# The last stage's ranking of experts placed one expert later on VectorE

## The chip, the cores and the metric

The program runs on all 8 cores of one Trainium2 chip. Every core runs the same program on its own 256 tokens, and the cores send nothing to each other. The metric is the device time of the slowest core, in microseconds (us).

## The reference, cut to what matters

The network has four blocks in a row, each wrapped as `x = x + layernorm(block(layernorm(x)))`. The change touches the fourth, a mixture of 8 experts on 2048 tokens (256 for each core), with hidden size 256 and an inner size of 512:

```python
probs = softmax(x @ router_w.T)
w = _top_p_weights(probs, TOP_P)          # 0.9
out = zeros_like(x)
for e in range(n_exp):                    # 8
    g = silu(x @ gate_w[e].T)
    u = x @ up_w[e].T
    y = g * u @ down_w[e].T
    out = out + y * w[:, e:e + 1]
```

`_top_p_weights` ranks a token's 8 probabilities and keeps those whose running sum, in falling order, is at most 0.9 (and the first that exceeds it). So every expert's result `y` can be computed before the ranking is known; the weights `w` are needed only where `y` is scaled and added.

## The kernel before, in words

The fourth stage is `top_p_ffn`. Experts are counted from 0 here and in all that follows, so the third expert is `e = 2`. Each engine runs a list of instructions in the order in which they are written; engines meet only at semaphores. There is no scheduler: the order is the order of the code.

Products keep nearly float32 accuracy by splitting each operand into a high part (a copy rounded to float32r) and a low part (the rest), and by multiplying in three passes (`three_pass`, L83 to L85).

**TensorE** runs `up(e)` and `down(e)`: `up(0)`, the router's logits, then for `e = 1..7` `up(e)` followed by `down(e - 1)`, and at the end `last_down()`. `up(e)` makes the gate and up products of an expert in two pairs of inner blocks, `mp = 0, 1`; pairs are numbered through as `n = 2 * e + mp`. In each pair the gate products come first, 12 matmuls, then the up products, 12 matmuls; so `up(e)` has 48 matmuls and `down(e)` 24. Gate results go to `g_bank[mp]`, up results to `u_bank[mp]`. Before writing `u_bank[mp]` again TensorE waits until pair `n - 2` has been multiplied by VectorE (`s_h`). `down(e)` writes its two token tiles to `y_bank[e % 2]`, so experts 0, 2, 4 and 6 share one pair of banks, and experts 1, 3, 5 and 7 the other.

**ScalarE** takes `silu` of a gate result (L472), makes the high part `h_hi` of the product (L477), and behind an expert's two pairs splits off the high parts of the up weights of `e + 2` (four pieces) and of the down weights of `e + 1` (two pieces), both L338.

**GpSimd** makes the low parts of the gate and up weights of every expert (L342, four pieces of 128x512).

**VectorE** makes the product `h` of a pair (L571) and its low part `h_lo` (L574); behind an expert's two pairs it scales and adds the result of the expert before (`add_expert(e - 1)`, L544 for expert 0, L547 for the others, one instruction for each of two token tiles) and makes the low parts of the down weights of `e + 1` (`split_down_lo`, L342, two pieces). In the shadow of expert 1 it also does the routing: `route(0)`, three small steps, behind the first pair, and `route(1)`, the ranking, behind the second: 11 instructions, of which L524, the seven of L526 and L529 are TENSOR_TENSOR operations on the 8x8 table of comparisons of each token. `route(1)` ends by writing the weights `w`, which every `add_expert` reads.

The wait that ties TensorE's down products to the additions stands in `down(e)`:

```python
if e >= 2:
    pe.wait_ge(s_acc, NO * (e - 1))
```

`NO` is 2, and `s_acc` is raised by one with each added token tile. The queue of SyncE fetches the weights of experts 4 to 7 into the slot of the expert that is done: expert `e`'s fetch waits until `down(e - 4)` is complete.

Of the kernel before, what the change touches and what calls it, by code (L numbers as in the profile page):

```python
# [345 lines left out]
def top_p_ffn(nc, block, x, ident, half, entry, weights, w_dram, out_dram, s_out):  # L346
    with ExitStack() as ctx:
# [58 lines left out]
        def last_piece(i):  # L406

            return (E4 * PAIRS - 1) % 2, i, slice(i * OWN, (i + 1) * OWN)

        UP, DOWN = len(UP_PIECES), len(DOWN_PIECES)  # L410
        PAIRS = M4 // 2

        @block.sync
        def _(sp):
            for e in range(weights.slots, E4):

                sp.wait_ge(s_y, NO * (e - weights.slots + 1))
                sp.dma_start(weights.staged[:, e % weights.slots, :], w_dram[e]).then_inc(weights.landed[e], 16)
            for i in range(NO):
                sp.wait_ge(addn.s_x, i + 1)  # L420
                sp.dma_start(out_dram[:, i, :], x[:, PRE + i, :]).then_inc(s_out, 16)
            sp.wait_ge(s_out, 16 * NO)
# [67 lines left out]
        @block.vector  # L490
        def _(dve):
            tally = Tally(dve)

            def step(ins):
                tally(ins, s_step)
                tally.settle(s_step)

            dve.wait_ge(s_rws, 1)
            dve.tensor_tensor(rw_lo[:, :, :], rw[:, :, :], rw_hi[:, :, :], ALU.subtract).then_inc(s_rws, 1)
            for k in range(KH):  # L500
                prep.take_lo(dve, k, turned[k])

            def subtract_max():
                dve.wait_ge(s_lgT, 1)
                dve.tensor_copy(lgT[:, :], lg_bank[0:E4, 0:OWN]).then_inc(s_lgc, 1)
                dve.wait_ge(s_lg, 1)
                step(dve.tensor_copy(p[:, :, :], lg_bank[:, 0:NO * E4].rearrange("p (t e) -> p t e", e=E4)))
                step(dve.tensor_reduce(row[:, :, 0], p[:, :, :], AX.X, ALU.max))
                dve.tensor_tensor(p[:, :, :], p[:, :, :], row[:, :, :].broadcast_to([P, NO, E4]), ALU.subtract)\
                   .then_inc(s_ms, 1)  # L510


            pj = p[:, :, :].unsqueeze(2).broadcast_to([P, NO, E4, E4])
            pe_ = p[:, :, :].unsqueeze(3).broadcast_to([P, NO, E4, E4])

            def route(part):
                if part == 0:
                    dve.wait_ge(s_exp, 1)
                    step(dve.tensor_reduce(row[:, :, 0], p[:, :, :], AX.X, ALU.add))
                    step(dve.reciprocal(row[:, :, 0], row[:, :, 0]))  # L520
                    step(dve.tensor_tensor(p[:, :, :], p[:, :, :], row[:, :, :].broadcast_to([P, NO, E4]), ALU.mult))
                if part == 1:

                    step(dve.tensor_tensor(pair[:, :, :, :], pj, pe_, ALU.is_gt))  # L524
                    for e in range(1, E4):
                        ins = dve.tensor_tensor(pair[:, :, e, 0:e], p[:, :, 0:e],  # L526
                                                p[:, :, e:e + 1].broadcast_to([P, NO, e]), ALU.is_ge)
                    step(ins)
                    step(dve.tensor_tensor(pair[:, :, :, :], pair[:, :, :, :], pj, ALU.mult))  # L529
                    step(dve.tensor_reduce(w[:, :, :], pair[:, :, :, :], AX.X, ALU.add))  # L530

                    step(dve.scalar_tensor_tensor(w[:, :, :], w[:, :, :], TOP_P, p[:, :, :], ALU.is_le, ALU.mult))

            def split_down_lo(e):
                for q, cols in enumerate(DOWN_PIECES):
                    dve.wait_ge(s_down_hi, DOWN * (e - AHEAD4) + q + 1)
                    weights.split_lo(dve, e, cols).then_inc(s_down_lo, 1)

            def add_expert(e, tiles=range(NO)):
                for t in tiles:  # L540
                    dve.wait_ge(s_y, NO * e + t + 1)
                    y = y_bank[e % 2][t][:, 0:HID]
                    if e == 0:
                        dve.tensor_scalar(acc[:, t, :], y, w[:, t, 0:1], None, ALU.mult).then_inc(s_acc, 1)  # L544
                    else:
                        dve.wait_ge(s_acc, NO * (e - 1) + t + 1)
                        dve.scalar_tensor_tensor(acc[:, t, :], y, w[:, t, e:e + 1], acc[:, t, :], ALU.mult, ALU.add)\  # L547
                           .then_inc(s_acc, 1)

            for e in range(E4):  # L550
                for mp in range(PAIRS):
                    n = PAIRS * e + mp
                    if n == PAIRS * E4 - 1:
                        dve.wait_ge(s_hl, n - 1)
                        for i in range(2):
                            slot, i, half_ = last_piece(i)
                            dve.wait_ge(s_u, n + i + 1)
                            dve.wait_ge(s_last_silu, i + 1)
                            dve.tensor_tensor(h[:, slot, i, :], sg[:, slot, i, :], last_up[i][:, 0:OWN], ALU.mult)\
                                .then_inc(s_last_h, 1)  # L560
                        for i in range(2):
                            slot, i, half_ = last_piece(i)
                            dve.wait_ge(s_last_hh, i + 1)
                            dve.tensor_tensor(h_lo[:, e % 2, 2 * mp + i, :], h[:, slot, i, :],
                                              h_hi[:, e % 2, 2 * mp + i, :], ALU.subtract).then_inc(s_last_hl, 1)
                        continue
                    dve.wait_ge(s_u, n + 1)
                    dve.wait_ge(s_silu, n + 1)
                    if n >= 2:
                        dve.wait_ge(s_hl, n - 1)  # L570
                    dve.tensor_tensor(h[:, n % 2, :, :], sg[:, n % 2, :, :],  # L571
                                      u_bank[mp][:, :].rearrange("p (m n) -> p m n", m=2), ALU.mult).then_inc(s_h, 1)
                    dve.wait_ge(s_hh, n + 1)
                    dve.tensor_tensor(h_lo[:, e % 2, 2 * mp:2 * mp + 2, :], h[:, n % 2, :, :],  # L574
                                      h_hi[:, e % 2, 2 * mp:2 * mp + 2, :], ALU.subtract).then_inc(s_hl, 1)
                    if e == 1:
                        route(mp)
                if e == 0:
                    subtract_max()
                else:  # L580
                    add_expert(e - 1)
                if AHEAD4 <= e + 1 < E4:
                    split_down_lo(e + 1)
            for t in range(NO):
                add_expert(E4 - 1, [t])
                dve.wait_ge(s_acc, NO * (E4 - 1) + t + 1)
                addn.take_stats(dve, t, acc[:, t, :])
            for t in range(NO):
                dve.wait_ge(addn.norm.s_moments, t + 1)
                dve.tensor_scalar(acc[:, t, :], acc[:, t, :], addn.norm.moments[:, t, 0:1], None, ALU.subtract)\  # L590
                    .then_inc(s_centered, 1)
            for t in range(NO):
                dve.wait_ge(s_centered, t + 1)
                dve.wait_ge(addn.norm.s_rstd, t + 1)
                dve.scalar_tensor_tensor(x[:, PRE + t, :], acc[:, t, :], addn.norm.moments[:, t, 1:2],
                                         x[:, PRE + t, :], ALU.mult, ALU.add).then_inc(addn.s_x, 1)
# [1843 lines left out]
```

## Time and profile before

| what | value |
|---|---|
| median of 3 runs | 247.17 us (247.1 to 247.31) |
| the profiled execution's own time | 246.6 us |
| its span, slowest core (core 3) | 244.9 us |
| spans of all cores | 244.3 to 244.9 us |
| TensorE busy | 226.6 us, 93% of the span |
| VectorE busy | 171.1 us, 70% |
| ScalarE busy | 156.0 us, 64% |
| GpSimd busy | 138.0 us, 56% |

The span runs from the first to the last instruction of a core; the time of the execution also holds what lies around it, 1.7 us here. The fourth stage takes about the last 80 us of the span. Busy shares are means over the whole program, so the sections that follow look at the stage itself and at the order of its instructions.

### The profile page before, as it was taken

The numbers are of one execution on the slowest core, as the hardware profiler recorded it, in microseconds if no ns is written. First come the engines' busy times: TensorE is split into PE (matmuls) and PEld (weight loads), VectorE is DVE, ScalarE is ACT, GpSimd is POOL, SyncE is SP. The second block draws the span as 40 slices with busy tenths as digits, with TensorE's granted clock in tenths as the row PEclk, the third lists the DMA queues.
The fourth block names the chain that finished last, engine by engine and source line by source line (L and its number), as shares of the span: only waits on it lengthen the run. The fifth ranks groups of instructions, "written<-read, shape, count | busy, mean of one in ns | idle before, by whom it ended". The sixth has DMA issues, their size and how long they took to land.

```text
span 244.9 us, 4307 instructions; the slowest of 8 cores (244.3 to 244.9 us)
## 1 busy us (share of the span) xinstructions
PE 226.6 (93%) x1515; PEld 186.6 (76%) x1515; DVE 171.1 (70%) x364; ACT 156.0 (64%) x305; POOL 138.0 (56%) x176
## 2 busy tenths in 40 slices
PE   7899999998899999898897999899999699999992
PEld 7888878887475666676595554589999599999991
DVE  2887499997678888785376231672658875776785
ACT  7757787346457788865258987836766167458430
POOL 6146893556139767777922544766637175695402
PEclk9999999999999999999999999999999989999998
DMA  5998000000000000019992000000008524470001
GB/s 130 321 342 296 21 3 0 3 0 0 0 0 3 1 0 0 1 24 277 311 325 94 3 0 4 0 1 4 0 3 257 147 113 130 157 229 0 3 1 43
DMA packets 3333, 19.88 MB, mean 81 GB/s; under 512 B 1008, under 2 KB 1264, under 8 KB 2032
## 3 DMA queue, kind: packets, MB, share of 16 engines
q1 hardware_dynamic: 3312, 19.61, 25.3%
q8 instruction: 12, 0.20, 0.3%
q14 instruction: 9, 0.07, 0.1%
HBM read 19.34 MB, written 0.26 MB: 80 GB/s over the span
## 4 chain that ended last, share of the span: by engine, by line
PE 50%; DVE 23%; ACT 13%; issue 5%; POOL 5%; DMA 2%; SPq 0%; POOLq 0%; DVEq 0%; ACTq 0%
PE ffn_bank L83 8%; PE ffn_bank L84 7%; PE ffn_bank L85 7%; PE attn_bank L1230 3%; PE attn_bank L83 3%; PE attn_bank L1212 3%; ACT ffn_h_hi L1438 3%; DMA attn_staged<-w 2%; PE attn_bank L84 2%; PE attn_bank L85 2%; ACT ffn_relu L1424 2%; PE attn_bank L96 2%; DVE attn_y_lo L2179 2%; DVE ffn_pair L526 2%; DVE attn_el L2143 1%
## 5 line engine op out<-in xcount | busy, mean ns | idle before, releaser
L85 PE MATMUL ffn_bank<-ffn_xT_hi,all_w_lo 128*128 128x256 f32 (+2 forms) x136 | 39.6, 291 | 0.0
L342 POOL TENSOR_TENSOR all_w_lo<-all_w,third_w_hi 128x512 fp32r<-128x512 f32 x16 | 22.5, 1438 | 14.7 <-ACT third_w_hi L338 14.7
L342 POOL TENSOR_TENSOR all_w_lo<-all_w,ffn_w_hi 128x512 fp32r<-128x512 f32 x16 | 22.1, 1413 | 13.2 <-ACT ffn_w_hi L338 13.2
L477 ACT ACTIVATE ffn_h_hi<-ffn_h 128x512 fp32r<-128x512 f32 x15 | 9.5, 632 | 27.2 <-DVE ffn_h L571 27.2
L85 PEld LDWEIGHTS ffn_bank<-ffn_xT_hi,all_w_lo 128*128 128x128 f32 (+1 forms) x136 | 26.1, 192 | 0.5
L1387 POOL TENSOR_TENSOR ffn_h_lo<-ffn_h,ffn_h_hi 128x512 fp32r<-128x512 f32 x14 | 18.1, 1296 | 6.6 <-ACT ffn_h_hi L1438 6.6
L83 PE MATMUL ffn_bank<-ffn_xT_hi,ffn_w_hi 128*128 128x256 f32 x64 | 18.9, 296 | 2.3 <-DVE ffn_h L571 2.3
L982 POOL TENSOR_TENSOR attn_at<-attn_at,attn_tri 128x256 f32<-128x256 f32 (+1 forms) x12 | 10.9, 916 | 17.4 <-ACT attn_at L1041 17.4
L84 PE MATMUL ffn_bank<-ffn_xT_lo,ffn_w_hi 128*128 128x256 f32 x64 | 18.7, 292 | 0.0
L574 DVE TENSOR_TENSOR ffn_h_lo<-ffn_h,ffn_h_hi 128x512 fp32r<-128x512 f32 x15 | 11.1, 743 | 10.5 <-ACT ffn_h_hi L477 10.5
L83 PE MATMUL ffn_bank<-ffn_xT_hi,third_w_hi 128*128 128x256 f32 x64 | 18.0, 281 | 0.0
L84 PE MATMUL ffn_bank<-ffn_xT_lo,third_w_hi 128*128 128x256 f32 x64 | 17.8, 278 | 0.0
L1041 ACT ACTIVATE attn_at<-attn_bank 128x512 f32<-128x512 f32 x28 | 15.4, 601 | 3.4 <-PE attn_bank L1212 3.2
L84 PE MATMUL ffn_bank<-all_w_lo,ffn_h_hi 128*128 128x256 f32 x56 | 15.7, 281 | 0.0
L83 PEld LDWEIGHTS ffn_bank<-ffn_xT_hi,ffn_w_hi 128*128 128x128 f32 x64 | 12.7, 199 | 2.5 <-issue 2.5
L1428 ACT ACTIVATE ffn_square<-ffn_relu 128x512 f32<-128x512 f32 x17 | 10.8, 633 | 5.5 <-DVE ffn_relu L1515 5.2
L1507 DVE TENSOR_TENSOR ffn_square_up<-ffn_square,ffn_bank 128x512 f32<-128x512 f32 x16 | 11.0, 688 | 3.8 <-ACT ffn_square L1428 3.1
L338 ACT ACTIVATE ffn_w_hi<-all_w 128x512 fp32r<-128x512 f32 x24 | 13.3, 620 | 0.0
L338 ACT ACTIVATE third_w_hi<-all_w 128x512 fp32r<-128x512 f32 x24 | 13.2, 617 | 0.0
L1592 PE MATMUL ffn_bank<-ffn_xs,all_w_hi 128*128 128x512 f32 x32 | 12.9, 403 | 0.2 <-DVE ffn_square_up L1507 0.2
L84 PEld LDWEIGHTS ffn_bank<-ffn_xT_lo,ffn_w_hi 128*128 128x128 f32 x64 | 12.8, 201 | 0.0
L1593 PE MATMUL ffn_bank<-ffn_xs,all_w_lo 128*128 128x512 f32 x32 | 12.7, 395 | 0.0
(390 smaller groups left out, 759.6 us busy)
## 6 DMA issues: line engine op xcount, KB each, us to landing
all_w<-w SPq DMA_DIRECT2D x8, 1536.0 KB, 9.2
all_w<-w SPq DMA_DIRECT2D x1, 3216.0 KB, 18.2
attn_staged<-w SPq DMA_DIRECT2D x3, 512.0 KB, 8.9
all_w<-w SPq DMA_DIRECT2D x1, 1024.0 KB, 19.7
all_x<-x SPq DMA_DIRECT2D x2, 256.0 KB, 3.8
attn_staged<-w SPq DMA_DIRECT2D x1, 280.0 KB, 6.0
out<-all_x SPq DMA_DIRECT2D x2, 128.0 KB, 1.7
all_carry<-carry SPq DMA_DIRECT2D x1, 0.5 KB, 9.4
```

What stands on the lines that cost most here:

```text
L83: pe.matmul(out, w_hi, x_hi, start=start, stop=False, skip_group_check=True)
L84: pe.matmul(out, w_hi, x_lo, start=False, stop=False, skip_group_check=True)
L85: return pe.matmul(out, w_lo, x_hi, start=False, stop=stop, skip_group_check=True)
L338: act.activation(self.hi[e % len(self.hi)][:, cols], self.staged[:, e % self.slots, cols], ACT.Copy).then_inc(done, 1)
L342: return eng.tensor_tensor(self.lo[:, at, cols], self.staged[:, at, cols], self.hi[e % len(self.hi)][:, cols], ALU.subtract)
L574: dve.tensor_tensor(h_lo[:, e % 2, 2 * mp:2 * mp + 2, :], h[:, n % 2, :, :], h_hi[:, e % 2, 2 * mp:2 * mp + 2, :], ALU.subtract).then_inc( ...
L982: pool.tensor_tensor(diag, diag, mask, ALU.mult).then_inc(s_mask, 1)
L1041: act.activation(out, src, ACT.Square, scale=D3 ** -0.5).then_inc(s_at, 1)
L1387: eng.tensor_tensor(out, h[:, n % 4, :], hi, ALU.subtract).then_inc(done, 1)
L1507: dve.tensor_tensor(qu[:, n % 2, :], q[:, n % 2, :], u_bank[n % 2][:, :], ALU.mult).then_inc(s_qu, 1)
L1592: pe.matmul(bk[:, :], wcol(w_hi, "routed", 2 * (n - 1) + which), xs[:, :], start=True, stop=False)
L1593: ins = pe.matmul(bk[:, :], wcol(w_lo, "routed", 2 * (n - 1) + which), xs[:, :], start=False, stop=True)
```

## The change

The ranking `route(1)` moves from behind the second pair of expert 1 to behind the second pair of expert 2. The addition of expert 0, which needs the ranking, moves with it: behind expert 1 nothing is added, and behind expert 2 experts 0 and 1 are. `route(0)` stays where it was. Nothing is added or left out.

```diff
                     dve.wait_ge(s_hh, n + 1)
                     dve.tensor_tensor(h_lo[:, e % 2, 2 * mp:2 * mp + 2, :], h[:, n % 2, :, :],
                                       h_hi[:, e % 2, 2 * mp:2 * mp + 2, :], ALU.subtract).then_inc(s_hl, 1)
-                    if e == 1:
-                        route(mp)
+                    if (e, mp) in ((1, 0), (2, PAIRS - 1)):
+                        route(e - 1)
                 if e == 0:
                     subtract_max()
-                else:
-                    add_expert(e - 1)
+                for former_e in {0: (), 1: (), 2: (0, 1)}.get(e, (e - 1,)):
+                    add_expert(former_e)
                 if AHEAD4 <= e + 1 < E4:
                     split_down_lo(e + 1)
```

On VectorE the six instructions of expert 2's down weights and its two pairs pass ahead of the ranking. This is the first place of the difference, behind the second pair of expert 1 (`+` is the changed kernel; `third_w_hi` is the high part of expert 2's weights, `ffn_pair` the table of comparisons):

```order
 L571 TENSOR_TENSOR ffn_h<-ffn_sg,ffn_bank 128x512
 L574 TENSOR_TENSOR ffn_h_lo<-ffn_h,ffn_h_hi 128x512
+L342 TENSOR_TENSOR all_w_lo<-all_w_54,third_w_hi 128x512 x2
+L571 TENSOR_TENSOR ffn_h<-ffn_sg,ffn_bank 128x512
+L574 TENSOR_TENSOR ffn_h_lo<-ffn_h,ffn_h_hi 128x512
+L571 TENSOR_TENSOR ffn_h<-ffn_sg,ffn_bank 128x512
+L574 TENSOR_TENSOR ffn_h_lo<-ffn_h,ffn_h_hi 128x512
 L524 TENSOR_TENSOR ffn_pair<-ffn_p 128x128
 L526 TENSOR_TENSOR ffn_pair<-ffn_p 128x2
```

The ranking now starts behind expert 2's second `h_lo`.

The second place on VectorE is the end of the ranking, where the additions stand (L544 adds expert 0, the first L547 expert 1, the last row splits expert 3's down weights):

```order
 L532 SCALAR_TENSOR_TENSOR ffn_w<-ffn_w,ffn_p 128x16
 L544 TENSOR_SCALAR ffn_acc<-ffn_bank,ffn_w 128x256 x2
-L342 TENSOR_TENSOR all_w_lo<-all_w_54,third_w_hi 128x512 x2
-L571 TENSOR_TENSOR ffn_h<-ffn_sg,ffn_bank 128x512
-L574 TENSOR_TENSOR ffn_h_lo<-ffn_h,ffn_h_hi 128x512
-L571 TENSOR_TENSOR ffn_h<-ffn_sg,ffn_bank 128x512
-L574 TENSOR_TENSOR ffn_h_lo<-ffn_h,ffn_h_hi 128x512
 L547 SCALAR_TENSOR_TENSOR ffn_acc<-ffn_bank,ffn_w,ffn_acc 128x256 x2
 L342 TENSOR_TENSOR all_w_lo<-all_w_54,ffn_w_hi 128x512 x2
```

Both additions now stand together, and the split for expert 3 comes behind them.

On TensorE nothing moves. This is the place, the same in both kernels, where `up(3)` ends and `down(2)` begins; the names behind "waits" are semaphores whose numbers are used again from an earlier stage, here in the order `s_acc`, `s_hl`, `s_down_lo`:

```order
L84 MATMUL ffn_bank<-ffn_xT_lo,ffn_w_hi 128x256
L85 MATMUL ffn_bank<-ffn_xT_hi,all_w_lo 128x256
L83 MATMUL ffn_bank<-third_w_hi,ffn_h_hi 128x256 [waits attn0_x_landed0,attn0_v_full,attn0_t1]
L84 MATMUL ffn_bank<-all_w_lo,ffn_h_hi 128x256
L85 MATMUL ffn_bank<-third_w_hi,ffn_h_lo 128x256
```

The first matmul of `down(2)` waits for `s_acc` to reach 2, which is expert 0's addition of both token tiles, in either kernel.

## Rows read from the trace of the kernel before

**Rows 1.** Spans and mean granted TensorE clock, by core.

```profile
core 0: 244.6 us, clock 0.999
core 3: 244.9 us, clock 0.988
```

**Rows 2.** TensorE's waits in the last stage, core 3: total, times, longest us.

```profile
PE ffn_bank L83 <- DVE ffn_h L571: 2.3, 1, 2.3
```

**Rows 3.** Timeline of VectorE, core 3: start, us, operation, idle before it.

```profile
184.81 0.69 DVE L574 TENSOR_TENSOR ffn_h_lo<-ffn_h,ffn_h_hi 128x512 fp32r<-128x512 f32 x1 [0.70 <-ACT ffn_h_hi L477]
185.42 1.41 DVE L524 TENSOR_TENSOR ffn_pair<-ffn_p 128x128 f32<-128x128 f32 x1
186.86 3.82 DVE L526 TENSOR_TENSOR ffn_pair<-ffn_p 128x2 f32<-128x2 f32 x7
190.71 0.29 DVE L529 TENSOR_TENSOR ffn_pair<-ffn_pair,ffn_p 128x128 f32<-128x128 f32 x1
...
191.57 0.88 DVE L544 TENSOR_SCALAR ffn_acc<-ffn_bank,ffn_w 128x256 f32<-128x256 f32 x2
192.36 1.28 DVE L342 TENSOR_TENSOR all_w_lo<-all_w,third_w_hi 128x512 fp32r<-128x512 f32 x2
193.56 0.68 DVE L571 TENSOR_TENSOR ffn_h<-ffn_sg,ffn_bank 128x512 f32<-128x512 f32 x1
...
197.54 0.87 DVE L547 SCALAR_TENSOR_TENSOR ffn_acc<-ffn_bank,ffn_w,ffn_acc 128x256 f32<-128x256 f32 x2
199.53 2.77 DVE L342 TENSOR_TENSOR all_w_lo<-all_w,ffn_w_hi 128x512 fp32r<-128x512 f32 x2 [1.12 <-ACT ffn_w_hi L338]
202.22 0.68 DVE L571 TENSOR_TENSOR ffn_h<-ffn_sg,ffn_bank 128x512 f32<-128x512 f32 x1
```

**Rows 4.** Timeline of TensorE, core 3: `up(3)`, `down(2)`, `up(5)`, `down(4)`, last matmuls.

```profile
190.48 0.28 PE L83 MATMUL ffn_bank<-ffn_xT_hi,ffn_w_hi 128*128 128x256 f32 x1
...
194.39 0.36 PE L83 MATMUL ffn_bank<-ffn_xT_hi,ffn_w_hi 128*128 128x256 f32 x1 [2.33 <-DVE ffn_h L571]
...
200.25 0.28 PE L83 MATMUL ffn_bank<-third_w_hi,ffn_h_hi 128*128 128x256 f32 x1
...
211.48 0.28 PE L83 MATMUL ffn_bank<-ffn_xT_hi,ffn_w_hi 128*128 128x256 f32 x1
...
217.18 0.29 PE L83 MATMUL ffn_bank<-third_w_hi,ffn_h_hi 128*128 128x256 f32 x1
...
239.60 0.39 PE L652 MATMUL ffn_bank<-ffn_w_hi,ffn_h_lo 128*128 128x256 f32 x2
```

**Rows 5.** Timeline of TensorE, core 0, at the same places.

```profile
194.32 0.36 PE L83 MATMUL ffn_bank<-ffn_xT_hi,ffn_w_hi 128*128 128x256 f32 x1 [2.32 <-DVE ffn_h L571]
...
198.67 0.28 PE L83 MATMUL ffn_bank<-third_w_hi,ffn_h_hi 128*128 128x256 f32 x1
...
203.45 0.39 PE L83 MATMUL ffn_bank<-ffn_xT_hi,third_w_hi 128*128 128x256 f32 x1 [0.40 <-POOL all_w_lo L342]
...
239.35 0.39 PE L652 MATMUL ffn_bank<-ffn_w_hi,ffn_h_lo 128*128 128x256 f32 x2
```

**Rows 6.** Two stretches, core 3: PE, PEld, DVE, ACT, POOL busy, PEclk, DMA.

```profile
192.07:194.85 2.78, 0.46 (x4) 0.49 (x5) 2.17 (x4) 0.57 (x2) 0.00 (x0) 1.00 0.90 243
194.85:198.26 3.41, 3.41 (x19) 3.41 (x18) 2.62 (x5) 2.54 (x6) 0.77 (x1) 0.50 0.68 263
```

**Rows 7.** Timeline of GpSimd, core 3: up-weight splits for experts 3 and 4.

```profile
185.38 5.11 POOL L342 TENSOR_TENSOR all_w_lo<-all_w,ffn_w_hi 128x512 fp32r<-128x512 f32 x4 [5.71 <-ACT ffn_w_hi L338]
197.49 5.97 POOL L342 TENSOR_TENSOR all_w_lo<-all_w,third_w_hi 128x512 fp32r<-128x512 f32 x4 [7.00 <-ACT third_w_hi L338]
```

**Rows 8.** Timeline of ScalarE, core 3: down weights of 2, up weights of 6.

```profile
186.77 1.14 ACT L338 ACTIVATE third_w_hi<-all_w 128x512 fp32r<-128x512 f32 x2
...
214.11 2.18 ACT L338 ACTIVATE third_w_hi<-all_w 128x512 fp32r<-128x512 f32 x4
```

**Rows 9.** DMA issues from 170 us on: queue, count, KB each, us to landing.

```profile
all_w<-w SPq DMA_DIRECT2D x4, 1536.0 KB, 7.9
```

## The prediction

> **What bounds the kernel now.** I read the cores first: the spans lie within 0.6 us of each other, but core 0 ran at a mean clock of 0.999 and core 3 at 0.988 [rows 1], so something costs some cores TensorE clock and leaves others alone. Then TensorE's waits in the last stage: on core 3 there is exactly one, 2.3 us long, for the product `h` that VectorE makes at L571 [rows 2]. From 200.25 us to the last matmul TensorE of core 3 never waits again [rows 2, 4], so whatever moves the start of `down(2)` on that core moves the end by as much.
>
> The one wait has its cause on VectorE. Behind `h_lo` of pair 3 it runs the ranking from 185.42, then adds expert 0 from 191.57, splits expert 2's down weights from 192.36, and only then makes the product of pair 4, at 193.56 [rows 3]. TensorE in `up(3)` may not write `u_bank[0]` again before that product: it stands from about 192.1 to 194.39 [rows 4]. Behind the stall comes a second cost. From 194.85 to 198.26 the granted clock of core 3 is 0.50, that is 1.2 GHz in place of 2.4, and 19 matmuls begin in 3.41 us [rows 6]. From the restart to the start of `down(2)` core 3 takes 200.25 - 194.39 = 5.86 us and core 0 takes 198.67 - 194.32 = 4.35 us for the same matmuls [rows 4, 5]. So the clock cost core 3 1.51 us and core 0 nothing.
>
> Core 0, though, ends only 0.25 us ahead (last matmuls at 239.35 and 239.60), since it then waits for others, such as 0.40 us for GpSimd [rows 4, 5]. What it meets is the chain of VectorE and ScalarE: from one expert's first product to the next, 193.56 to 202.22, takes 8.66 us [rows 3], with ScalarE's splits between. TensorE alone needs 5.70 us for an `up` (211.48 to 217.18 [rows 4]) and about half of that, 2.85, for a `down` with half the matmuls: 8.55. The two are nearly level, with TensorE behind on core 3 and the chain in front on core 0. Both have to be followed.
>
> **The change, step by step.** Durations are the same instructions' own.
>
> 1. *What is freed.* VectorE is through with pair 3 by 185.42 [rows 3] and turns to expert 2's down weights. ScalarE delivers their first half at about 186.77 + 1.14 / 2 = 187.34 [rows 8]; with 0.08 to be seen, VectorE begins at 187.42. GpSimd began its four subtractions at 185.38 [rows 7]. That is the position of expert 3's split, at 199.53 with GpSimd from 197.49 [rows 3, 7], 2.04 us behind in both cases; so the two pieces take what they took there, 202.22 - 199.53 = 2.69 us, and not the 1.20 that they took alone (192.36 to 193.56 [rows 3]). The product of pair 4 starts at 190.11 and is done at 190.79.
>
> 2. *Where TensorE's wait goes.* `up(3)` starts at 190.48 [rows 4] and needs that product after its first 12 of 48 matmuls: 190.48 + 5.70 / 4 = 191.9. It is there 1.1 us early. GpSimd's last piece also must be there: slowed as in its second row, it ends at 185.38 + 5.97 = 191.35 [rows 7], 0.55 us early. The stall of 2.3 us goes, and with it the 1.51 us of low clock. `up(3)` runs through and ends at 190.48 + 5.70 = 196.2.
>
> 3. *What is late next.* Pairs 4 and 5 on VectorE take 197.54 - 193.56 = 3.98 us [rows 3]: from 190.11 to 194.09. Then comes the ranking, as long as before if it meets GpSimd as before: 191.57 - 185.42 = 6.15 us [rows 3], to 200.24. Expert 0's two additions, 0.88 us, end at 201.12. But the first matmul of `down(2)` waits for `s_acc` to reach 2, as it overwrites the bank from which expert 0 is added. From the end of VectorE's work to the start of a waiting matmul the old stall shows 194.39 - (193.56 + 0.68) = 0.15 us [rows 3, 4]. So `down(2)` starts at 201.27, where it was 200.25: **+1.02 us**, although the old figure already holds a stall and a clock loss. TensorE stands from 196.3 to 201.27, about 5 us, with `up(4)`, `down(3)` and everything else queued behind that one matmul; SyncE's fetch for expert 6 and ScalarE's split of expert 4's down weights wait for `down(2)` in turn.
>
> 4. *The clock behind the new stall.* The trace has no 5 us stall with dense matmuls behind it in this stage. From below: nothing, as on core 0 after 2.3 us. From above: two such low stretches, 2 x 1.51 = 3.02 us. The nearest row is the low stretch after 2.3 us, worth 1.51 us on core 3. The new stall is twice as long, and the time is the slowest core's, so I take a little more than that row: **+1.7 us**.
>
>    A rule bears on this. The Trainium skill (TensorE: Matmul & The Clock Gate, section Part 1: The HAM clock gate) says that the low clock is the resting state, released by activity, and that the monitor runs free of the kernel, so that the place of a change varies between runs. The trace agrees in that the same stall cost core 3 and spared core 0. By the rule no core would be spared after 5 us, and the sum for core 0 too would be about +2.5; by the rows alone core 0's would be about +1.0. My sum, made for the slowest core, stays the same by both.
>
> 5. *The chain on VectorE.* Behind the ranking come expert 0's additions, expert 1's (0.87 us, [rows 3]) and expert 3's split, which now runs without GpSimd beside it and takes 1.20. The first two starts are 0.79 apart (191.57 to 192.36), so pair 6's product starts at about 200.24 + 0.79 + 0.87 + 1.20 = 203.1, where it was 202.22: +0.9 us. That is the floor on every core, even one whose clock is spared. It is less than TensorE's shift, so on the slowest core it costs nothing further: the end follows TensorE.
>
> 6. *Hidden things.* Expert 6's weights are fetched when `down(2)` is done: 201.27 + 2.85 + 1.5 for the low clock = 205.6, plus 7.9 [rows 9] is 213.5; ScalarE wants them at 214.11 [rows 8] + 0.9 = 215.0. They are 1.5 us early. If two low stretches fell on it they would be about level, and the chain has over 1 us to give by then. Expert 2's split pays 1.49 us for GpSimd beside it, which step 2's margin of 1.1 us already holds; expert 3's is shorter by as much.
>
> Sum: 1.02 + 1.7 = **+2.7 us**. Against the profiled execution's own time, 246.6, that is 249.3; its time stands 0.57 below the median of the runs, so against 247.17 I forecast **249.9 us**.
>
> **The rivals.**
>
> *The clock spares the slowest core.* Then TensorE gives +1.02 and the chain +0.9: 247.17 + 1.0 = 248.2. For it speaks core 0; against it that all eight cores would have to be spared after a stall of twice the length. 5 in 100.
>
> *Two low stretches* on the slowest core: 1.02 + 3.02 = +4.0, 251.2. Against it, the low clock there lasted a single stretch, and TensorE was busy throughout it, as it would be now. 9 in 100.
>
> *The ranking gets shorter at its new place* (the rival on the other side). L524 took 1.41 us on 128x128 elements while GpSimd worked, and L529, of the same shape, took 0.29 just after GpSimd had ended at 190.49 [rows 3, 7]; seven L526 on far fewer elements took 3.82. So the ranking mostly waits for GpSimd. Without it L524 would take 0.29 and L526 at most 7 x 0.29 = 2.03: the ranking falls by 1.12 + 1.79 = 2.91 us, `down(2)` starts at 198.4, its stall shrinks to 2.0, and against 200.25 the kernel gains 1.9 us: 245.3. It decides once more than about 2.7 us of the 6.15 go. Against it: GpSimd's work starts from ScalarE's splits right behind the same pair. It began 0.04 us ahead of L524 before (185.38), and one expert later it begins 3.93 us behind pair 4's product (197.49 against 193.56), so at 194.04 against my 194.09. 3 in 100.
>
> The Trainium skill (SBUF — State Buffer, section Who interferes with whom) says that VectorE with two SBUF inputs and GpSimd lock one read path for a whole instruction, and whoever issues first holds it. The trace agrees with the 1.41 against 0.29. By it the lead of 0.05 us could turn; L524 then slips in ahead, and GpSimd's four still have to be waited for.
>
> *The stall goes and nothing takes its place*: the change as one would read it from VectorE alone, 247.17 - 2.3 - 1.5 = 243.4, or down to the chain's pace. It needs expert 0's addition not to be waited for by `down(2)`. The code says otherwise. 1 in 100.
>
> The forecast itself, one low stretch or somewhat more, has 82 in 100.
>
> **How the numbers follow.** The forecast is the likeliest case, 249.9; its own spread is 249.2 to 250.6, the clock's price between 1.0 and 2.4 us. The range of 8 in 10 runs from 248.5, which leaves out the spared clock, to 251.1, just under the two full stretches. A measurement of this kernel tells about 0.2% (0.5 us) from no change. Slower by more than that: 0.95, which holds the forecast and both clock cases. Faster: 0.04, the two last rivals. Within: 0.01.
>
> **What would show each step.** In the changed kernel's profile TensorE's wait for `h` in `up(3)` should be gone, with pair 4's product near 190.1 (step 1, 2). One wait of about 5 us should stand before the first matmul of `down(2)`, ended by VectorE's addition L544 near 201.1 (step 3). The granted clock should be at its lower level for 3 to 4 us behind it, on core 0 as well if the rule holds (step 4). L524 and L526 should again take 1.4 and 3.8 us, with GpSimd beside them. Pair 6's product should start near 203.1 (step 5). I would be wrong if the ranking ran in the open, or if TensorE at the end were caught up by some slack that I read as none.

## The result and the profile after

The changed kernel takes 250.38 us (median of 4 runs, 250.12 to 250.71) where the kernel before takes 247.24 (4 runs). The ratio is 1.0116, with a 95% interval from 1.0084 to 1.0148: slower by about 3.1 us. The forecast was 249.9, between 248.5 and 251.1. Some executions of every kernel run longer, with a lower granted clock on the cores of one die; those that stand over 1.5% above their kernel's fastest are left out of every median and ratio here.

The profiled execution took 250.71 us. Its cores, three of the eight, by span and mean granted clock:

```profile
core 0: 248.1 us, clock 0.990
core 1: 247.1 us, clock 0.983
core 2: 248.9 us, clock 0.986
```

Against [rows 1], no core is spared the low clock now: core 0's mean has fallen from 0.999 to 0.990. Core 2 is the slowest, and the rows below are its own unless another is named. It entered the stage 0.27 us later than core 3 did before (`up(3)` starts at 190.75 here, at 190.48 in [rows 4]); that much is taken off when places are compared.

TensorE's waits in the last stage (total, times, longest us), to be held against [rows 2]:

```profile
PE ffn_bank L83 <- DVE ffn_acc L544: 4.9, 1, 4.9
```

The wait for the product `h` is gone and one for expert 0's addition has come, more than twice as long. The timeline of VectorE (start, us, operation, idle before it), which answers to [rows 3], shows why:

```profile
187.69 2.78 DVE L342 TENSOR_TENSOR all_w_lo<-all_w,third_w_hi 128x512 fp32r<-128x512 f32 x2 [1.91 <-ACT third_w_hi L338]
190.39 0.68 DVE L571 TENSOR_TENSOR ffn_h<-ffn_sg,ffn_bank 128x512 f32<-128x512 f32 x1
...
194.36 1.40 DVE L524 TENSOR_TENSOR ffn_pair<-ffn_p 128x128 f32<-128x128 f32 x1
195.79 3.75 DVE L526 TENSOR_TENSOR ffn_pair<-ffn_p 128x2 f32<-128x2 f32 x7
199.58 0.29 DVE L529 TENSOR_TENSOR ffn_pair<-ffn_pair,ffn_p 128x128 f32<-128x128 f32 x1
...
200.44 0.88 DVE L544 TENSOR_SCALAR ffn_acc<-ffn_bank,ffn_w 128x256 f32<-128x256 f32 x2
...
202.01 1.28 DVE L342 TENSOR_TENSOR all_w_lo<-all_w,ffn_w_hi 128x512 fp32r<-128x512 f32 x2
203.21 0.68 DVE L571 TENSOR_TENSOR ffn_h<-ffn_sg,ffn_bank 128x512 f32<-128x512 f32 x1
```

VectorE now idles 1.91 us ahead of expert 2's split, makes pair 4's product at 190.39 (193.56 before), and starts the ranking at 194.36. The ranking, from 194.36 to 200.44, takes 6.08 us (6.15 before), and the addition that `down(2)` waits for ends at 200.44 + 0.88 = 201.32. On TensorE, `up(3)`, `down(2)`, `up(4)`, `down(3)` and the last matmuls begin at

```profile
190.75 0.28 PE L83 MATMUL ffn_bank<-ffn_xT_hi,ffn_w_hi 128*128 128x256 f32 x1
...
201.46 0.55 PE L83 MATMUL ffn_bank<-third_w_hi,ffn_h_hi 128*128 128x256 f32 x1 [4.85 <-DVE ffn_acc L544]
...
206.72 0.41 PE L83 MATMUL ffn_bank<-ffn_xT_hi,third_w_hi 128*128 128x256 f32 x1
...
212.74 0.28 PE L83 MATMUL ffn_bank<-ffn_w_hi,ffn_h_hi 128*128 128x256 f32 x1
...
243.69 0.39 PE L652 MATMUL ffn_bank<-ffn_w_hi,ffn_h_lo 128*128 128x256 f32 x2
```

and the stretches from `down(2)` to `down(3)` look like this (PE, PEld, DVE, ACT, POOL busy, PEclk, DMA share, GB/s):

```profile
201.46:206.72 5.26, 5.26 (x25) 5.26 (x25) 3.86 (x8) 1.92 (x4) 0.00 (x0) 0.50 0.01 3
206.72:212.74 6.02, 6.02 (x49) 6.02 (x49) 4.69 (x6) 3.60 (x8) 5.60 (x4) 0.92 0.75 216
```

The whole of `down(2)` runs at 0.50 of the clock, 1.2 GHz, and takes 5.26 us for 24 matmuls; a part of `up(4)` does too. On core 0 the low clock ended inside `down(2)`:

```profile
201.90:206.33 4.43, 4.43 (x24) 4.43 (x25) 3.72 (x7) 1.11 (x2) 0.00 (x0) 0.61 0.01 4
206.33:211.90 5.57, 5.57 (x50) 5.57 (x49) 3.76 (x5) 4.24 (x8) 4.32 (x4) 1.00 0.54 194
```

`up(4)` at the full clock takes 5.57 us, and `down(2)` half a typical `up`, 2.85 as the prediction had it; together 8.4. So from the first matmul of `down(2)` to that of `down(3)` core 2 lost 11.28 - 8.4 = 2.9 us to the clock, and core 0 10.00 - 8.4 = 1.6 us.

Where the low stretch lies against the restart of TensorE tells the cores apart. The first fence has core 2's in two pieces, ahead of its restart at 201.46 and behind it. The second has the piece of core 1's that lies inside its stall, which ended at 200.52. The third has core 0's, whose clock fell 0.24 us behind its restart at 201.90:

```profile
200.81:201.46 0.65, 0.00 (x1) 0.03 (x1) 0.65 (x3) 0.00 (x0) 0.00 (x0) 0.50 0.00 0
201.46:207.64 6.18, 6.18 (x29) 6.18 (x30) 4.78 (x10) 2.84 (x6) 0.50 (x1) 0.50 0.01 3
```

```profile
197.84:200.52 2.68, 0.00 (x0) 0.03 (x1) 2.54 (x9) 0.00 (x0) 0.58 (x1) 0.50 0.00 0
```

```profile
202.14:205.55 3.41, 3.41 (x18) 3.41 (x18) 2.71 (x6) 1.11 (x2) 0.00 (x0) 0.50 0.02 5
```

The low stretch is 6.83 us long on core 2, 0.65 of them inside the stall, and 3.41 us on core 0. About half of what lies behind the restart is lost, as the clock is at half. On all the other cores it is 6.83 us long too, and 1.2 to 2.7 us of it pass inside the stall, where they cost nothing: core 2's is the dearest case of the eight.

The balance of the two profiled executions closes: `down(2)` starts 1.21 us later than in [rows 4] (0.27 of them brought from earlier stages), the clock costs 2.9, and the last matmul starts at 243.69 in place of 239.60, 4.09 us later; the times are 250.71 and 246.6, 4.1 apart. The medians are 3.1 apart. Both times of a profiled execution lie at the side of their runs that makes the gap larger.

### The profile page after: what moved, and what is told of

Same layout as the page of the kernel before. It is cut to its first block, busy times and chain, and to the rows that moved or that the text cites. A ratio compares the mean times of both kernels' runs of the same rounds, so it can differ in the third digit from the quotient of the medians.

```text
span 248.9 us, 4307 instructions; the slowest of 8 cores (247.1 to 248.9 us)
## 1 busy us (share of the span) xinstructions
PE 228.0 (92%) x1515; PEld 187.5 (75%) x1515; DVE 171.0 (69%) x364; ACT 156.3 (63%) x305; POOL 138.1 (55%) x176
## 4 chain that ended last, share of the span: by engine, by line
PE 48%; DVE 25%; ACT 13%; issue 5%; POOL 5%; DMA 2%; POOLq 0%; SPq 0%; DVEq 0%; ACTq 0%
PE ffn_bank L83 7%; PE ffn_bank L84 7%; PE ffn_bank L85 7%; PE attn_bank L1230 3%; PE attn_bank L83 3%; PE attn_bank L1212 3%; ACT ffn_h_hi L1438 2%; PE attn_bank L84 2%; PE attn_bank L85 2%; DMA all_x<-x 2%; ACT ffn_relu L1424 2%; PE attn_bank L96 2%; DVE all_w_lo L342 2%; DVE attn_y_lo L2179 2%; DVE ffn_pair L526 2%
## 5 line engine op out<-in xcount | busy, mean ns | idle before, releaser
L85 PE MATMUL ffn_bank<-ffn_xT_hi,all_w_lo 128*128 128x256 f32 (+2 forms) x136 | 39.0, 287 | 0.0
L342 POOL TENSOR_TENSOR all_w_lo<-all_w,ffn_w_hi 128x512 fp32r<-128x512 f32 x16 | 22.9, 1467 | 19.7 <-ACT ffn_w_hi L338 19.7
L342 POOL TENSOR_TENSOR all_w_lo<-all_w,third_w_hi 128x512 fp32r<-128x512 f32 x16 | 21.5, 1378 | 10.4 <-ACT third_w_hi L338 10.4
L85 PEld LDWEIGHTS ffn_bank<-ffn_xT_hi,all_w_lo 128*128 128x128 f32 (+1 forms) x136 | 25.5, 188 | 0.5
L574 DVE TENSOR_TENSOR ffn_h_lo<-ffn_h,ffn_h_hi 128x512 fp32r<-128x512 f32 x15 | 11.2, 743 | 10.5 <-ACT ffn_h_hi L477 10.5
L83 PE MATMUL ffn_bank<-ffn_xT_hi,ffn_w_hi 128*128 128x256 f32 x64 | 18.1, 283 | 0.0
L84 PE MATMUL ffn_bank<-ffn_xT_lo,ffn_w_hi 128*128 128x256 f32 x64 | 18.0, 281 | 0.0
L84 PE MATMUL ffn_bank<-all_w_lo,ffn_h_hi 128*128 128x256 f32 x56 | 16.8, 300 | 0.0
L83 PE MATMUL ffn_bank<-third_w_hi,ffn_h_hi 128*128 128x256 f32 x32 | 10.2, 318 | 4.9 <-DVE ffn_acc L544 4.9
L342 DVE TENSOR_TENSOR all_w_lo<-all_w,third_w_hi 128x512 fp32r<-128x512 f32 x8 | 10.8, 1372 | 5.5 <-ACT third_w_hi L338 5.5
```

Of the source, the lines that this page charges most:

```text
L83: pe.matmul(out, w_hi, x_hi, start=start, stop=False, skip_group_check=True)
L84: pe.matmul(out, w_hi, x_lo, start=False, stop=False, skip_group_check=True)
L85: return pe.matmul(out, w_lo, x_hi, start=False, stop=stop, skip_group_check=True)
L342: return eng.tensor_tensor(self.lo[:, at, cols], self.staged[:, at, cols], self.hi[e % len(self.hi)][:, cols], ALU.subtract)
```

## The experiments

Eight measurements in two groups of four, each group on one chip, with runs of the kernel before beside it. The ratio, with its 95% interval, is always to that kernel. Its median was 247.06 us in the first group (the copied result, the two with TensorE kept busy, the first of the ranking in the gaps) and 247.13 in the second. In the second its runs spread from 246.82 to 250.43, which widens the intervals there and draws the ratios down; so times are compared by their medians, each less the 247.06 or 247.13 of its own group.

### Expert 0's result copied out, so that `down(2)` need not wait for its addition

```diff
-                        dve.tensor_scalar(acc[:, t, :], y, w[:, t, 0:1], None, ALU.mult).then_inc(s_acc, 1)
+                        dve.wait_ge(s_y0, t + 1)
+                        dve.tensor_scalar(acc[:, t, :], y0[:, t, :], w[:, t, 0:1], None, ALU.mult).then_inc(s_acc, 1)
...
+                if e == 1:
+                    for t in range(NO):
+                        dve.wait_ge(s_y, t + 1)
+                        dve.tensor_copy(y0[:, t, :], y_bank[0][t][:, 0:HID]).then_inc(s_y0, 1)
                 for former_e in {0: (), 1: (), 2: (0, 1)}.get(e, (e - 1,)):
...
-                if e >= 2:
+                if e == 2:
+                    pe.wait_ge(s_y0, NO)
+                elif e > 2:
                     pe.wait_ge(s_acc, NO * (e - 1))
```

> The changed kernel, but VectorE copies expert 0's result out of its PSUM bank into SBUF behind expert 1's second pair (two copies of 128x256), and down(2) waits for these copies and no longer for expert 0's addition; the addition then reads the copy. Theory (the new stall is the wait of down(2) for the addition; behind it the chain of VectorE and ScalarE is 0.9 us later than before): the 5 us stall ahead of down(2) is gone, down(2) starts near 196.5, but up(4) then has to wait for the product of pair 6, which the ranking still holds until about 203.9, so a stall of 3 to 3.5 us stands there, with a low clock behind it. Time 248.2 to 248.9: faster than the changed kernel by 1.5 to 2, still slower than the kernel before. Rival (only the wait for the addition costs, the chain has slack): the time falls to the old one less its old stall, 243.4 to 244.5. Rival (the ranking itself costs its length wherever it stands in VectorE's list): no change against the changed kernel, 250.4.

Measured: 248.38 us, ratio 1.0047 (1.0028 to 1.0067). Core 7, the slowest, has `down(2)` at 195.93, without a wait, and the wait stands where it was expected, ahead of `up(4)`'s up products. TensorE, and behind it the stretch at the low clock:

```profile
195.93 0.29 PE L83 MATMUL ffn_bank<-third_w_hi,ffn_h_hi 128*128 128x256 f32 x1
...
203.34 0.48 PE L83 MATMUL ffn_bank<-ffn_xT_hi,third_w_hi 128*128 128x256 f32 x1 [2.98 <-DVE ffn_h L574]
```

```profile
203.34:206.90 3.56, 3.56 (x17) 3.56 (x18) 2.31 (x5) 2.69 (x6) 0.46 (x1) 0.52 0.57 200
```

(Line numbers are those of this kernel; L574 makes the product `h`.) The copies take 0.75 us in VectorE's idle time. So the stall ahead of `down(2)` was that wait, but the kernel without it still stands 1.3 us above the one before (the changed kernel 3.0 to 3.1 us), since the ranking then holds up pair 6. Both rivals fall.

### TensorE kept busy through the new stall

```diff
+                            again = 7 if (n, i) == (7, 1) and wt is up_w else 1
-                            for k in range(KH):
+                            for k in list(range(KH)) * again:
```

> The changed kernel, but TensorE makes the last block of expert 3's up products seven times in place of once, so that 36 more matmuls (4.3 us at the full clock) fill most of the 5.1 us for which it stands ahead of down(2). Nothing else waits for that block before 205 us. Theory (the loss of the slowest core is 1.0 us of later start and 1.7 to 2.9 us of low clock): the clock stays at its upper level, down(2) starts where it does in the changed kernel, and the time is 247.2 + 1.0 = 248.2, with cores nearly equal. Rival (the low clock is hidden by the chain, as on core 0 before): no change against the changed kernel, 250.4.

Measured: 248.08 us, ratio 1.0048 (1.0028 to 1.0068). The wait shrank to 0.6 us, and the clock stayed up. TensorE's first matmul of `down(2)` on core 2, the slowest, and the stretch behind it:

```profile
201.28 0.36 PE L83 MATMUL ffn_bank<-third_w_hi,ffn_h_hi 128*128 128x256 f32 x1 [0.62 <-DVE ffn_acc L544]
```

```profile
201.20:207.00 5.80, 5.72 (x49) 5.76 (x50) 4.40 (x8) 2.39 (x5) 0.04 (x1) 1.00 0.31 70
```

`down(2)` begins no earlier for it, and the kernel is faster than the changed one all the same. It stands 1.0 us above the kernel before, where the changed one stood 3.1 us above in its first measurement and 3.0 in the second (the last experiment here). The difference, 2.0 to 2.1 us, is the low clock's price for the slowest core, measured by itself. What is left is the later start: behind it TensorE of core 2 waits nowhere.

### TensorE kept busy through the old stall

```diff
+                            again = 4 if (n, i) == (6, 1) and wt is gate_w else 1
-                            for k in range(KH):
+                            for k in list(range(KH)) * again:
```

> The kernel before, but TensorE makes the second block of pair 6's gate products four times in place of once: 18 more matmuls (2.1 us) in the 2.5 us for which it waits in up(3). Theory (in the kernel before the chain of VectorE and ScalarE stands just ahead of TensorE's end, so that the low clock costs almost nothing there): all cores behave as core 0 did, with no low clock; the time falls by 0.2 to 0.3 us only, 246.9. Rival (the low clock was paid in full): 247.2 - 1.5 = 245.7.

Measured: 246.87 us, ratio 0.9998 (0.9977 to 1.0018). The gain is 0.2 us by the medians and at most 0.6 us by the interval; the 1.5 us of the rival is ruled out. Core 3's waits in the stage show what takes the low clock's place, as on core 0 in [rows 5]:

```profile
PE ffn_bank L83 <- POOL all_w_lo L342: 0.4, 1, 0.4
PE ffn_bank L83 <- DVE ffn_h L571: 0.2, 1, 0.2
```

So the same kind of edit to TensorE is worth 2.0 to 2.1 us behind the new stall and next to nothing behind the old one: before, the other engines' chain stood level with TensorE, and the low clock was hidden by it.

### The ranking one pair earlier

```diff
-                    if (e, mp) in ((1, 0), (2, PAIRS - 1)):
-                        route(e - 1)
+                    if (e, mp) in ((1, 0), (2, 0)):
+                        route(0 if (e, mp) == (1, 0) else 1)
```

> The changed kernel with the ranking behind expert 2's first pair in place of its second; both additions stay behind the second pair. In the changed kernel pair 4 ends at 192.4 and GpSimd's fourth subtraction at 191.6, so the ranking runs there with GpSimd idle. Theory (most of the ranking's 6.15 us is waiting for GpSimd): L524 takes about 0.3 us and L526 about 0.7 for all seven, the ranking about 2.0 in all; pair 5 follows near 194.4, TensorE waits 0.2 us for it and 0.7 us ahead of down(2) for expert 0's addition, with no low clock; the chain starts pair 6 about 1.3 us earlier than before: 245.3 to 246.0, faster than both kernels. Rival (the ranking takes its 6 us wherever it stands): pair 5 at 198.5, a stall of 3.7 us in up(3) and a further one ahead of down(2): 249.5 to 251.

Measured: 245.13 us, ratio 0.9893 (0.9838 to 0.9949): 2.0 us faster than the kernel before, just under the expected range. VectorE on core 6:

```profile
192.68 0.29 DVE L524 TENSOR_TENSOR ffn_pair<-ffn_p 128x128 f32<-128x128 f32 x1
193.00 0.63 DVE L526 TENSOR_TENSOR ffn_pair<-ffn_p 128x2 f32<-128x2 f32 x7
...
194.52 0.69 DVE L571 TENSOR_TENSOR ffn_h<-ffn_sg,ffn_bank 128x512 f32<-128x512 f32 x1
```

and GpSimd there:

```profile
185.97 5.95 POOL L342 TENSOR_TENSOR all_w_lo<-all_w,ffn_w_hi 128x512 fp32r<-128x512 f32 x4 [5.73 <-ACT ffn_w_hi L338]
196.47 5.97 POOL L342 TENSOR_TENSOR all_w_lo<-all_w,third_w_hi 128x512 fp32r<-128x512 f32 x4 [4.55 <-ACT third_w_hi L338]
```

GpSimd is through at 191.92 and starts again at 196.47. Between them the same 11 instructions take 194.52 - 192.68 = 1.84 us in place of 6.15: L524 0.29 for 1.41, the seven L526 0.63 for 3.82. TensorE does not wait for pair 5, as was expected of it, but 0.5 us ahead of `down(2)` and 0.5 us for GpSimd in `up(4)`, and the clock stays up. The rival, a ranking of fixed length, falls.

### The ranking in the gaps of VectorE

```diff
...
                                       u_bank[mp][:, :].rearrange("p (m n) -> p m n", m=2), ALU.mult).then_inc(s_h, 1)
+                    if e in (1, 2):
+                        rank(n - 2)
                     dve.wait_ge(s_hh, n + 1)
                     dve.tensor_tensor(h_lo[:, e % 2, 2 * mp:2 * mp + 2, :], h[:, n % 2, :, :],
...
-                    if (e, mp) in ((1, 0), (2, PAIRS - 1)):
-                        route(e - 1)
```

`rank(0)` is the old `route(0)`; `rank(1)` to `rank(3)` are the ranking cut in three.

> The ranking cut in four parts, each placed between a pair's product h and its low part, where VectorE waits 0.70 us for ScalarE's high part: the three normalising steps in pair 2, the first table operation and three of the seven small ones in pair 3, the other four in pair 4, the last three operations in pair 5; expert 0's and expert 1's additions behind expert 2's pairs as in the changed kernel. Theory (the ranking costs only where it holds up pair 4 or expert 0's addition, and most of its 6.15 us is waiting for GpSimd, which is idle in these gaps but for pair 4's): no stall of TensorE in the stage, expert 0's addition ends near 195.7, ahead of the end of up(3) at 196.2, the chain starts pair 6 about 2.8 us earlier than before: 244.0 to 244.6. Rival (the small operations cost their VectorE time of over 0.5 us each wherever they stand): pairs 3 to 5 each grow by 1.5 us or more and TensorE waits for them, 246 to 247.

Measured: ratio 0.9850 (0.9808 to 0.9892), from four runs: 242.94, 242.97, 242.98 and the profiled one, 245.07, in which one core lost 2.5 us to the others ahead of this stage. For the second measurement of the same kernel:

> The kernel with the ranking in the gaps once more, since four of its seven runs were disturbed: 242.9 to 243.0, equal to the kernel without a ranking within 0.3 us, if the ranking is wholly hidden there; 0.5 us or more above it if not.

Measured: 243.08 us, ratio 0.9808 (0.9745 to 0.9871), 4.0 to 4.1 us faster than the kernel before in both measurements. The first expectation, 244.0 to 244.6, was over one us too high: it let VectorE's chain, 2.8 us earlier, set the time. The trace has no wait of TensorE in the stage, and `down(2)` begins at 196.88 on core 0, 3.4 us earlier than in [rows 4]:

```profile
196.88 0.29 PE L83 MATMUL ffn_bank<-third_w_hi,ffn_h_hi 128*128 128x256 f32 x1
```

VectorE on core 0, with the pieces of the ranking and expert 0's addition:

```profile
184.21 0.28 DVE L523 TENSOR_TENSOR ffn_pair<-ffn_p 128x128 f32<-128x128 f32 x1
184.53 0.31 DVE L525 TENSOR_TENSOR ffn_pair<-ffn_p 128x2 f32<-128x2 f32 x3
...
190.88 0.91 DVE L529 TENSOR_TENSOR ffn_pair<-ffn_p 128x8 f32<-128x8 f32 x4
...
193.03 0.28 DVE L533 TENSOR_TENSOR ffn_pair<-ffn_pair,ffn_p 128x128 f32<-128x128 f32 x1
...
194.49 0.87 DVE L565 TENSOR_SCALAR ffn_acc<-ffn_bank,ffn_w 128x256 f32<-128x256 f32 x2
```

The addition ends at 195.36, ahead of the end of `up(3)`. Of the small operations only the four of pair 4, which meet GpSimd's last subtraction, are held up: they take 0.91 us where three took 0.31 alone.

### The ranking left out

```diff
-                    step(dve.tensor_tensor(pair[:, :, :, :], pj, pe_, ALU.is_gt))
...
+                    step(dve.tensor_copy(w[:, :, :], p[:, :, :]))
```

> The kernel before with the ranking left out (the weights are the plain probabilities, by one copy in its place, so the output leaves out the top-p choice). What the ranking costs in the kernel before. Theory: no stall and no low clock in the stage; TensorE ends 2.5 + 1.5 = 4.0 us earlier on the slowest core, or the chain 3.5 us: 243.2 to 243.7. Rival (the chain or another engine holds the end): less than 2 us gained, over 245.

Measured: 243.27 us, ratio 0.9819 (0.9755 to 0.9882), as the theory had it. The ranking in the gaps, 243.08, equals it within the measurement, so it is wholly hidden there. Even the one small copy that stands for the ranking meets GpSimd here, on core 7:

```profile
185.95 1.30 POOL L342 TENSOR_TENSOR all_w_lo<-all_w,ffn_w_hi 128x512 fp32r<-128x512 f32 x1 [5.73 <-ACT ffn_w_hi L338]
185.99 1.29 DVE L524 COPY ffn_w<-ffn_p 128x16 f32<-128x16 f32 x1
```

### The changed kernel beside the others

> The changed kernel on the chip of the others, to have its price beside theirs: 250.1 to 250.7. Theory: a wait of 4.9 us ahead of down(2) on every core, a low stretch behind it of 3.4 to 6 us, different from core to core; the slowest core pays 2.3 to 2.9 us for the clock. Rival (the clock's price is 1.5 us on every core as in the kernel before): cores equal, 249.7.

Measured: 250.15 us, ratio 1.0093 (1.0051 to 1.0135), by the medians 3.0 us above the kernel before. In the profiled execution spans differ from 246.4 us (core 4, clock 0.989) to 248.7 (core 7, 0.984), and the stall on core 7 is again 4.9 us. Cores 2 and 4, with the shortest spans, had a low stretch of 3.41 us, the other six one of 6.83. The rival with equal cores falls: the low clock lasts differently long from core to core, and the slowest sets the time. The last two rows are the low stretches behind the restarts of the two cores.

```profile
core 4: 246.4 us, clock 0.989
...
core 7: 248.7 us, clock 0.984
```

```profile
200.39:203.38 2.99, 2.99 (x14) 2.99 (x15) 2.44 (x5) 0.52 (x1) 0.00 (x0) 0.50 0.02 5
```

```profile
201.67:206.73 5.06, 5.06 (x24) 5.06 (x25) 3.73 (x7) 1.72 (x4) 0.00 (x0) 0.50 0.01 3
```

## Why the prediction held, and where a term was too small

Step 1 and 2 (what is freed): shown. Take off 0.27 us and VectorE begins expert 2's split at 187.42 and pair 4's product at 190.12, where the prediction had 187.42 and 190.11. The old stall and its low clock are gone.

Step 3 (what is late next): shown by the profile and by the copied result. The step had the wait for `s_acc`, queued ahead of everything else on TensorE, and 201.27 for the start of `down(2)`; it started at 201.46 - 0.27 = 201.19. The term was 1.02 and is 0.94. With TensorE kept busy the kernel stood 1.0 us above the one before, this term alone; the chain's 0.7 us (step 5) is close behind it.

Step 4 (the clock behind the stall) had the right sign and too small a size, and its picture was wrong. It took 1.7 us, a little over [rows 6]'s single low stretch, for the slowest core. The slowest core of the profile paid 2.9 us, core 0 paid 1.6, and the experiment puts the price in the time at 2.0 to 2.1 us; the forecast came out 0.4 us low for this term. The forecast took one low stretch or somewhat more. In the kernel before six cores had one of 3.41 us and two none. In the changed kernel seven of the eight had one of 6.83 us, twice as long, and only core 0 one of 3.41. So the rival of two low stretches, given 9 in 100 and 3.02 us, had the length right. It came out too dear because a part of the stretch, from 0.65 us on core 2 to 2.7 us on core 1, passed in the stall itself, where TensorE had nothing to lose. Behind the restart 4.15 to 6.18 us of it were left on those seven cores, where the prediction looked for 3 to 4. That 1.7 us came as near as it did is in part luck, since neither the longer stretch nor its share inside the stall was worked out.

The prediction's reading of the Trainium skill (TensorE: Matmul & The Clock Gate, section Part 1: The HAM clock gate), that no core would be spared after 5 us, was borne out: the granted clock fell to 0.50 on all eight.

Step 5 (the chain as a floor): right, a little smaller. Pair 6's product started at 203.21 - 0.27 = 202.94, 0.72 us later than before, where the sum had 0.9. That it would not decide on the slowest core is shown by the profile, where TensorE waits nowhere behind `down(2)`. That it stood level with TensorE before is shown by the experiment with TensorE kept busy through the old stall; and with the result copied the chain holds TensorE up, at pair 6.

Step 6 (hidden things): expert 6's weights came in time, but with less to spare than the 1.5 us of the sum. Their fetch was issued at 206.95 and took 7.8 us, to 214.75, and ScalarE turned to them at 215.09. Expert 7's weights were overlooked. Their fetch waits for `down(3)`, and ScalarE of core 2 then stands 1.22 us for them:

```profile
225.05 2.20 ACT L338 ACTIVATE ffn_w_hi<-all_w 128x512 fp32r<-128x512 f32 x4 [1.22 <-DMA all_w<-w]
```

TensorE waits nowhere behind it, so it cost nothing on that core.

Of the rivals, the one on the other side named a real mechanism at the wrong place. The ranking's length is GpSimd's doing: 6.15 us beside it, 1.84 us without. At the changed kernel's place GpSimd starts at 194.32 and L524 at 194.36, the same 0.04 us ahead as before, since both follow the same pair; the reason against that rival held. Its price for the small operations, at most 7 x 0.29, was three times too high (0.63 measured). Its time, 245.3, also left out a low clock behind the 2.0 us stall that it kept, though 2.3 us had cost core 3 its 1.51. GpSimd's row, in answer to [rows 7]:

```profile
194.32 5.04 POOL L342 TENSOR_TENSOR all_w_lo<-all_w,third_w_hi 128x512 fp32r<-128x512 f32 x4 [2.70 <-ACT third_w_hi L338]
```

The traces show that the price on a core goes with how much of its low stretch lies behind the restart. What sets the moment in the stall at which the clock falls, and whether it stays low for 3.41 or 6.83 us, is open: no run here varied that by itself.

## What to carry to other kernels

When a long step is put off, ask first who waits for its result through a buffer: here the step freed one product, but held a bank that TensorE had to write again 4 us later. Price the clock behind a stall of an otherwise dense TensorE for the worst core, and do not take the low stretch of a shorter stall as the length of the new one; the part of it that passes inside the stall is free. Before a step is moved, see how much of its length is waiting for another engine: the gain here, 4 us of 247, came from cutting the same ranking into pieces and putting them where GpSimd was idle and VectorE waited anyway.

## What the runs showed of the hardware that was not expected

Beside GpSimd's subtractions of 1.3 us each, VectorE's tiny operations take the length of those: a 128x16 copy took 1.29 us, and seven comparisons that take 0.63 us together alone took 3.82. It is their number that counts here, not their size. In the kernel before the seven go in pairs, one pair to each of GpSimd's subtractions; here the first and the third pair (core 3), and the subtraction between them:

```profile
186.86 1.22 DVE L526 TENSOR_TENSOR ffn_pair<-ffn_p 128x2 f32<-128x2 f32 x2
...
187.95 1.29 POOL L342 TENSOR_TENSOR all_w_lo<-all_w,ffn_w_hi 128x512 fp32r<-128x512 f32 x1
...
189.25 1.34 DVE L526 TENSOR_TENSOR ffn_pair<-ffn_p 128x10 f32<-128x10 f32 x2
```

The Trainium skill (SBUF — State Buffer, section Who interferes with whom) has the shared read path as a lock held for a whole instruction, and counts copies among the operations that can ask for it. The trace agrees on both: the copy began 0.04 us behind a subtraction of GpSimd and ended 0.03 us behind it, at 187.28.

The length of a low stretch is no fixed price either: 6.83 us of it cost core 2 2.9 us, and core 1, where 2.68 us of it passed inside the stall, 1.9 us (`down(2)` at 200.52, `down(3)` at 210.86).
